# The last period of a fused attention kernel written apart: six subtracts on VectorE, one layer moved inwards, one split in two

**Trace summary.** One profiled execution on the slowest core, in us unless ns is written; L12 is line 12 of the kernel. 1 busy time (PEld: TensorE's weight loads), 2 busy tenths in 40 slices (PEclk: granted clock), 3 DMA queues, 4 the chain that ended last, 5 costly groups with the idle time before them and its releaser, 6 DMA issues.

```text
span 2180.4 us, 32336 instructions
## 1 busy us (share of the span) xinstructions
PE 2100.7 (96%) x9260; PEld 1589.0 (73%) x9260; DVE 1705.1 (78%) x2354; ACT 1797.2 (82%) x2653; POOL 1727.5 (79%) x967
## 2 busy tenths in 40 slices
PE   7999999999999999999998999999999999999996
PEld 6867777777777777777776777777777777777763
DVE  2367788887888887878886787787788888888883
ACT  3467888888889888889887888888888888888884
POOL 3367779877779877779876789777789788888885
PEclk9999999999999999999999999999999999999999
DMA  5111221223442222221433212222334211111111
GB/s 179 59 48 49 96 79 63 85 66 106 149 140 75 86 66 87 95 79 63 134 120 131 96 57 76 70 91 87 102 119 134 75 49 49 48 48 48 48 58 39
DMA packets 109827, 182.41 MB, mean 84 GB/s; under 512 B 12624, under 2 KB 32080, under 8 KB 109776
## 3 DMA queue, kind: packets, MB, share of 16 engines
q1 hardware_dynamic: 109776, 181.72, 25.3%
HBM read 108.27 MB, written 73.40 MB: 83 GB/s over the span
## 4 chain that ended last, share of the span: by engine, by line
PE 86%; DVE 5%; issue 4%; ACT 3%; POOL 2%; DMA 0%; ACTq 0%; DVEq 0%; POOLq 0%; SPq 0%
PE s_ps L379 10%; PE pv_ps L417 9%; PE s_ps L380 9%; PE s_ps L381 9%; PE pv_ps L379 7%; PE pv_ps L380 7%; PE pv_ps L381 7%; PE w_ps L397 4%; PE w_ps L379 3%; PE w_ps L380 3%; PE w_ps L381 3%; PE s_ps L435 3%; PE p_ps L422 2%; PE w_ps L422 2%; DVE sum_sb L867 1%
## 5 line engine op out<-in xcount | busy, mean ns | idle before, releaser
L767 POOL TENSOR_TENSOR s_sb<-s_sb,max_all 128x1024 f32<-128x1024 f32 x480 | 1146.1, 2404 | 0.0
L596 ACT ACTIVATE s_sb<-s_ps 128x1024 f32<-128x1024 f32 x512 | 526.2, 1028 | 118.0 <-PE s_ps L381 69.6
L847 DVE TENSOR_TENSOR max_sb<-s_ps,max_sb 128x1024 f32<-128x1024 f32 x480 | 584.9, 1218 | 48.4 <-ACT s_sb L596 43.3
L379 PE MATMUL s_ps<-q_hi,k_lo 128*128 128x512 f32 x1024 | 469.5, 458 | 32.1 <-DVE max_sb L844 22.7
L870 DVE TENSOR_TENSOR sum_sb<-p_ps,sum_sb 128x512 f32<-128x512 f32 x704 | 479.8, 682 | 0.0
L622 ACT ACTIVATE p_ps<-s_sb 128x512 f32<-128x512 f32 x768 | 435.6, 591 | 0.0
L755 POOL TENSOR_TENSOR nat_sum<-odd_nat,nat_sum 128x512 f32<-128x512 f32 x224 | 291.9, 1303 | 143.9 <-ACT odd_nat L626 143.9
L380 PE MATMUL s_ps<-q_lo,k_hi 128*128 128x512 f32 x1024 | 403.6, 394 | 0.0
L381 PE MATMUL s_ps<-q_hi,k_hi 128*128 128x512 f32 x1024 | 403.6, 394 | 0.0
L862 DVE TENSOR_TENSOR even_lo<-p_ps,even_hi 128x512 fp32r<-128x512 f32 x512 | 349.9, 683 | 48.3 <-ACT p_ps L622 48.3
L379 PEld LDWEIGHTS s_ps<-q_hi,k_lo 128*128 128x128 f32 x1024 | 193.6, 189 | 115.8 <-DVE max_sb L844 36.0
(11 more groups left out here) (124 smaller groups left out, 3210.4 us busy)
## 6 DMA issues: line engine op xcount, KB each, us to landing
x_raw<-in_x_dram SPq DMA_DIRECT2D x220, 256.0 KB, 4.1
out_dram<-x_raw SPq DMA_DIRECT2D x124, 256.0 KB, 2.4
s_sb<-in_x_dram SPq DMA_DIRECT2D x9, 1024.0 KB, 9.2
q_hi_scratch<-stage_hi SPq DMA_DIRECT2D x31, 256.0 KB, 2.0
q_lo_scratch<-stage_lo SPq DMA_DIRECT2D x31, 256.0 KB, 2.3
q_hi<-q_hi_scratch SPq DMA_DIRECT2D x31, 256.0 KB, 3.1
q_lo<-q_lo_scratch SPq DMA_DIRECT2D x31, 256.0 KB, 3.4
k_hi_scratch<-stage_hi SPq DMA_DIRECT2D x24, 256.0 KB, 2.0
```

Of the source, the lines that this page charges most:

```text
L379: pe.matmul(o, a_lo, b_hi, start=start, stop=False)
L596: act.activation(s_sb[:, p, :, :], s_ps[:, p % 2, :, :], ACT.Copy).then_inc(s_saved, 1)
L767: pool.tensor_tensor(s_sb[:, p, :, :], s_sb[:, p, :, :], max_all[:, None, :].broadcast_to([P, 2, QC]), ALU.subtract)\
L847: dve.tensor_tensor(max_sb[:, :, :], s_ps[:, p % 2, :, :], max_sb[:, :, :], ALU.max)\
```

**Old kernel.**

| | before |
|---|---|
| time, median of 3 | 2175.79 us (2175.72 to 2178.47) |
| profiled execution, its own time | 2182.24 us |
| profiled execution, span | 2180.4 us |
| PE busy | 2100.7 us (96%) |
| ACT busy | 1797.2 us (82%) |
| GpSimd (POOL) busy | 1727.5 us (79%) |
| DVE busy | 1705.1 us (78%) |

**Computes.**

```python
q = jnp.einsum('oc,bcn->bon', wq, xf) + bq[:, None]      # k and v alike; x is 4 x 512 x 64 x 64
energy = jnp.einsum('bci,bcj->bij', q, k)                # 128 channels, 4096 x 4096
attn = jax.nn.softmax(energy, axis=-1)
out = jnp.einsum('bcj,bij->bci', v, attn)
out = jnp.einsum('oc,bcn->bon', wo, out) + bo[:, None] + x
out2 = jnp.einsum('bhwij,ijk->bhwik', xr, wc)            # four groups of 128 channels of out
return jax.nn.gelu(out + out2, approximate=False)
```

**Patch.** In the last period DVE subtracts the maximum for pairs 2, 4, 6, 10, 12 and 14 (reading the broadcast maximum from PSUM), two pairs ahead of its use; GpSimd subtracts the other ten. The second layer of the chunk before runs on TensorE after the values of pair 8, into banks that the period has free, and its input is loaded at the period's start; its gelus stay behind the exponentials on ACT. The last chunk's second layer is split: its x parts are issued around the column sums and the broadcast of the reciprocals, the split products follow when the attention output is there. The low part of the last attention output is taken by DVE instead of GpSimd. The loops of GpSimd end one period earlier and its last period is written out.

```diff
-        y_last_ps = [s_ps[:, c % 2, c // 2, :] for c in range(CT)]
+        y2_ps = [s_ps[:, 0, 0, :], s_ps[:, 0, 1, :], w_ps[:, :], s_ps[:, 1, 0, :]]
+        y_last_ps = [s_ps[:, 1, 1, :], p_ps[:, 0, :], p_ps[:, 1, :], s_ps[:, 0, 0, :]]
+        sumc_last_ps = s_ps[:, 0, 1, 0:PT]
+        sumb_last_ps = w_ps[:, :]
...
+        Y_LAST_AT = 8
+        DVE_SUBS = (2, 4, 6, 10, 12, 14)
+        POOL_SUBS = tuple(p for p in range(PAIRS) if p not in DVE_SUBS)
...
-                    if g and p == Y_LOAD_AT:
+                    if g and p == (Y_LOAD_AT if g < G - 1 else 0):
                         load_xy(g - 1, project)
...
+            def layer2_x(m, c):
+                pe.matmul(y_last_ps[c], M_sb[:, c, :], x_last[:, c, :], start=True, stop=False)
+
+            def last_period(g):
+                for p in range(PAIRS):
+                    if p == 0:
+                        pe.wait_ge(a_done, g)
+                    values(p, g)
+                    if p == Y_LAST_AT:
+                        pe.wait_ge(a_lo_done, g)
+                        pe.wait_ge(rsum_saved, g)
+                        pe.wait_ge(y_saved, START + CT * (g - 1))
+                        for c in range(CT):
+                            pe.wait_ge(xy_loaded[c], 16 * g)
+                            layer2(c, g - 1, x_raw, y2_ps[c])
+                pe.wait_ge(x_last_loaded, 16)
+                pe.wait_ge(dve_sub_done, len(DVE_SUBS))
+                layer2_x(g, 0)
+                pe.wait_ge(sums_done, TILES * (g + 1))
+                layer2_x(g, 1)
+                pe.wait_ge(y_saved, START + CT * (g - 1) + 2)
+                sum_columns(g, sumc_last_ps)
+                layer2_x(g, 2)
+                pe.wait_ge(y_saved, START + CT * (g - 1) + 3)
+                sum_broadcast(g, sumb_last_ps)
+                pe.wait_ge(y_saved, START + CT * (g - 1) + 1)
+                layer2_x(g, 3)
+                pe.wait_ge(a_lo_done, g + 1)
+                for c in range(CT):
+                    split_product(y_last_ps[c], woM_lo[:, c, :], woM_hi[:, c, :], a_lo[:, :], a_hi[:, :],
+                                  start=False, stop=True).then_inc(y_ready, 1)
...
-            period(G - 1, ahead=False, project=False)
-            pe.wait_ge(x_last_loaded, 16)
-            pe.wait_ge(a_lo_done, G)
-            for c in range(CT):
-                layer2(c, G - 1, x_last, y_last_ps[c])
+            last_period(G - 1)
...
+                if not ahead:
+                    for c in range(CT):
+                        layer2(c, g - 1, x_raw, y2_ps[c])
+                    return
...
                 for p in range(PAIRS):
-                    if p == 0:
+                    if last and p in DVE_SUBS:
+                        pass
+                    elif p == 0:
...
-            with pool.Fori(G - CHUNKS, G) as g:
+            with pool.Fori(G - CHUNKS, G - 1) as g:
                 period(g, project=False)
-            split_a(G - 1)
+            period(G - 1, project=False, last=True)
...
+            def subtract(p):
+                dve.tensor_tensor(s_sb[:, p, :, :], s_sb[:, p, :, :],
+                                  maxb_ps[:, None, :].broadcast_to([P, 2, QC]), ALU.subtract)\
+                   .then_inc(dve_sub_done, 1)
+
             def period(g, first=False, ahead=True, project=True):
                 n = g + CHUNKS
+                if not ahead:
+                    dve.wait_ge(maxb_saved, g + 1)
                 for p in range(PAIRS):
+                    if not ahead and p + 2 in DVE_SUBS:
+                        subtract(p + 2)
...
             period(G - 1, ahead=False, project=False)
+            dve.wait_ge(a_hi_done, G)
+            dve.tensor_tensor(a_lo[:, :], rsum_all[:, :], a_hi[:, :].bitcast(fp32), ALU.subtract)\
+               .then_inc(a_lo_done, 1)
```

More of the change, by code:

```diff
@@ L164, in attention_conv_kernel @@
         first_sub_done = sem("first_sub_done")
+        dve_sub_done = sem("dve_sub_done")
         sub_done = sem("sub_done")
@@ L441, in max_broadcast, with sum_columns, sum_broadcast @@
                 broadcast_column(maxb_ps, max_col).then_inc(maxb_ready, 1)
-            def sum_columns(g):
+            def sum_columns(g, to=sumc_ps):
                 pe.wait_ge(total_done, g + 1)
                 for k in range(PT):
-                    mm = pe.matmul(sumc_ps[:, k:k + 1], sum_sb[:, 0, k * P:(k + 1) * P], ones[:, :],
+                    mm = pe.matmul(to[:, k:k + 1], sum_sb[:, 0, k * P:(k + 1) * P], ones[:, :],
                                    start=True, stop=True)
                 mm.then_inc(sumc_ready, 1)
-            def sum_broadcast(g):
+            def sum_broadcast(g, to=sumb_ps):
                 pe.wait_ge(rcol_done, g + 1)
-                broadcast_column(sumb_ps, rsum_col).then_inc(sumb_ready, 1)
+                broadcast_column(to, rsum_col).then_inc(sumb_ready, 1)
             def period(g, first=False, ahead=True, project=True, new_k=None, new_v=None):
@@ L493, in period @@
                             project_q(c, n, w_ps[:, :])
-                if not ahead:
-                    values(LAST, g)
                 if y:
@@ L596, in save, with exp_hi @@
                 act.activation(s_sb[:, p, :, :], s_ps[:, p % 2, :, :], ACT.Copy).then_inc(s_saved, 1)
-            def exp_hi(p, g, first):
+            def exp_hi(p, g, first, last=False):
                 if p == 0:
@@ L606, in exp_hi @@
                         sum_copy(g - 1)
-                act.wait_ge(sub_done, PAIRS * g + p + 1)
+                if last and p in DVE_SUBS:
+                    act.wait_ge(dve_sub_done, DVE_SUBS.index(p) + 1)
+                elif last:
+                    act.wait_ge(sub_done, PAIRS * g + POOL_SUBS.index(p) + 1)
+                else:
+                    act.wait_ge(sub_done, PAIRS * g + p + 1)
                 if p == 0:
@@ L634, in max_copy, with sum_copy @@
                 act.activation(max_all[:, :], maxb_ps, ACT.Copy).then_inc(maxb_saved, 1)
-            def sum_copy(g):
+            def sum_copy(g, of=sumb_ps):
                 act.wait_ge(sumb_ready, g + 1)
-                act.activation(rsum_all[:, :], sumb_ps, ACT.Copy).then_inc(rsum_saved, 1)
+                act.activation(rsum_all[:, :], of, ACT.Copy).then_inc(rsum_saved, 1)
             def split_a(g):
@@ L646, in period @@
                 y = not first
-                exp_hi(0, g, first)
+                exp_hi(0, g, first, not ahead)
                 for p in range(PAIRS):
@@ L656, in period @@
                         save(p, g + 1)
-                    exp_hi(p + 1, g, first)
+                    exp_hi(p + 1, g, first, not ahead)
                     if p == 0 and y:
@@ L681, in period @@
                         layer2(c, g - 1, x_raw, y_ps[c])
-                if ahead:
-                    max_copy(g + 1)
+                max_copy(g + 1)
                 if y:
                     layer2(CT - 1, g - 1, x_raw, y_ps[CT - 1])
-                if ahead:
-                    act.activation(warm[:, :], ones[:, :], ACT.Exp)
+                act.activation(warm[:, :], ones[:, :], ACT.Exp)
             act.wait_ge(b_loaded, 16 * 3)
@@ L723, in _ @@
             period(G - 1, ahead=False, project=False)
-            sum_copy(G - 1)
+            sum_copy(G - 1, sumb_last_ps)
             split_a(G - 1)
@@ L756, in native_sum, with period @@
                         .then_inc(natsum_done, 1)
-            def period(g, first=False, project=True):
+            def period(g, first=False, project=True, last=False):
                 n = g + CHUNKS
@@ L882, in total, with reciprocal @@
                    .then_inc(total_done, 1)
-            def reciprocal(g):
+            def reciprocal(g, of):
                 dve.wait_ge(sumc_ready, g + 1)
-                dve.reciprocal(rsum_col[:, :], sumc_ps).then_inc(rcol_done, 1)
+                dve.reciprocal(rsum_col[:, :], of).then_inc(rcol_done, 1)
             def normalise(g, first):
@@ L915, in period @@
                 total(g)
-                reciprocal(g)
+                reciprocal(g, sumc_ps if ahead else sumc_last_ps)
                 normalise(g, first)
```

**Predicted.** The prediction took DVE and its ping-pong with ACT to limit the pair loop, ending about where it did; tail savings of 5.1, about 0.5 and 4.7 us, about 10 in sum, gave 2175.8 - 10 = 2165.8 us, range 2161 to 2170.5.

**After the run.** The kernel needs nearly the same time, 0.43% less.

The changed kernel takes 2170.8 us (median of 8 runs, 2168.86 to 2171.89). The kernel before, run beside it, takes 2180.3 us (median of 8, 2175.72 to 2185.05). The ratio is 0.9957, with a 95% interval of 0.9945 to 0.9969: 9.5 us faster. The profiled execution has a span of 2169.6 us, 10.8 us less than that of before.

A forecast was written before the change was run, and what follows sets the result against it.

The forecast's parts named there:

- Where the gain comes from: Last period: the pair loop ends about where it did, last running sum at 2155.25; the gain of about 10 us follows it.
- The subtracts on DVE: Pair loop: six of sixteen subtracts free GpSimd of about 14 us and cost DVE about 7 us.
- a stall at the block: Middle of the pair loop: four layer-2 products on TensorE delay pair 9's values, which pair 11's exponentials need; about 4 us.
- The estimate of 1218 ns for one: Time of one DVE subtract, taken from the running max of the same shape with one PSUM operand.
- the other way that the prediction feared: Subtracts and block add in full, TensorE at lower clock: loop ends 13 us later, about 2179 us; chance of slower 0.02.
- From the last sum to the reciprocal: Tail without the four layer-2 products: two additions and column sums take about 3.2 us instead of 8.3, 5.1 us less.
- From the reciprocal to the last layer: Up to the last product's start, 4.9 us before: DVE's low part saves about 0.5 us, less a wait behind one x part.
- the last products: TensorE's last layer, 2168.47 to 2177.17 before: without its x parts 4 us, so 4.7 us less.
- the sum of 10: Total gain forecast for the tail, from the savings before the reciprocal, behind it and in the last layer: about 10 us.
- the base: Time of the kernel before that the forecast started from: 2175.8 us, less 10 gives 2165.8 us.

**Why the prediction was nearly right about the change and off by 5 us in the time.**

- **Where the gain comes from: right.** The prediction let the pair loop end where it ended and took about 10 us from behind the last running sum. In the traces the last period is 10.64 us shorter, 10.36 of them behind the last running sum (25.15 to 14.79 us) and 0.28 in the loop (49.14 to 48.86). Timed, the kernel takes 2170.8 us beside 2180.3 for the kernel before, 9.5 less.
- **The main cause: the four layer-2 products of the chunk ahead no longer stand between the last running sum and the column sums, which the reciprocal waits for.** They are 6.22 us of TensorE. With GpSimd subtracting all pairs, moving only this block from behind pair 15 to behind pair 8 shortened the tail from 21.04 to 14.78 us and left the loop at 49.2; timed, the two kernels took 2176.33 and 2170.61 us (on two chips; the kernel before took 2181.04 and 2181.8 beside them). The rest of the gain, 4.1 us, is there with the block at its old place and all subtracts on GpSimd (70.19 us for the period against 74.29): the x parts ahead of the wait, and the low part on DVE, 0.69 us where GpSimd took 1.26. The low part was not tried alone. The x parts were: put back behind the wait in the changed kernel, they made the tail 3.98 us longer, 2.26 us of the last layer's time being the lower clock.
- **The subtracts on DVE: worth nothing here, as forecast, and worth 5 us elsewhere.** The forecast was that six subtracts on DVE and a stall at the block leave the loop as long as it was. The estimate of 1218 ns for one came out at 1210. With all subtracts back on GpSimd the loop took 49.22 us and the kernel 2170.61. They did relieve the loop: with the block behind pair 15 it fell from 49.15 to 44.09 us when DVE took six. But the block behind pair 8 holds up the values of pair 9; ACT's exponentials of pair 11 wait 5.73 us for them and DVE 4.69 (estimated: about 4). The loop paced by GpSimd hid that wait, since GpSimd kept subtracting through it: there the block behind pair 8 cost 0.07 us of the loop. The loop freed by DVE's subtracts paid 4.77. So the two parts of the change cancelled, and the other way that the prediction feared, both adding in full to the loop, did not come about. Cut into eight pieces behind the odd pairs, the same block cost nothing: the loop took 44.08 us and the kernel 2165.79.
- **The sizes of the tail.** From the last sum to the reciprocal about 3.2 us were forecast and 3.82 measured: two x parts stand in front of the column sums, which start 1.4 us after DVE has the total (2157.64 against 2156.27). From the reciprocal to the last layer 0.5 us less was forecast, 0.28 measured. For the last products the forecast was 4 us and they took 3.07, with the granted clock at 1.00; where it fell on the way, in the kernel with the block behind pair 15 and six subtracts on DVE, the same products took 4.6. The misses of 0.6 and 0.2 us on one side and 0.9 on the other nearly cancel, and that the sum of 10 holds so closely is in part luck.
- **The step that failed: the base.** The last line of the sum was 2175.8 - 10. The 2175.8 is the median of three runs that lay within 2.75 us of each other, while the profiled execution of the same kernel had taken 2182.24. Five further runs took 2179.59 to 2185.05, and the median of all eight is 2180.3; two later sets of 12 and 14 runs have medians of 2181.8 and 2181.04. So the base was 4.5 us too low. From 2180.3 the same sum gives 2170.3, beside the measured 2170.8. The prediction names uncertainties of the gain and none of the base, though the profiled execution, 6.45 us above the median, had shown that the kernel's own level was not known to better than a few us. That gap is not what a profile adds: the span of 2180.4 us is shorter than that execution's own time, and the 2182.24 us lie inside the range of the later timed runs. Why the first three runs lay lower stays open; the last section shows where executions of this kernel come to differ.

**What to carry to other kernels.**

Independent work on an engine that feeds a loop of several engines can be free in pieces where one block is not: in the loop with six subtracts on DVE the same 6.22 us cost 4.8 us behind pair 8 and none in eight pieces. In the loop that GpSimd paced even the one block cost only 0.07 us. Relieving the engine that paces a stage paid here only where the same change put no new hold into that stage (5.1 us without a block in the loop, 0.4 with it), so each part is to be tried without the other. And a forecast of a time needs a range for the base as well as for the difference; three close runs are no such range when another execution of the same kernel lies 6 us away.

**What the runs showed of the hardware.**

**TensorE's clock behind short pauses.** Stretches of the tail with busy times of PE, PEld, DVE, ACT, POOL, then the granted clock, DMA share and GB/s. The kernel before:

```profile
2165.00:2168.40 3.40, 0.00 (x0) 0.00 (x0) 0.69 (x1) 1.23 (x2) 1.26 (x1) 0.69 0.01 4
2168.40:2172.40 4.00, 3.93 (x6) 2.17 (x7) 0.00 (x0) 0.56 (x1) 0.00 (x0) 0.50 0.00 0
```

The kernel after:

```profile
2161.20:2163.20 2.00, 0.11 (x1) 0.00 (x0) 1.30 (x2) 0.63 (x1) 0.00 (x0) 1.00 0.00 0
2163.20:2166.40 3.20, 3.06 (x12) 2.17 (x12) 0.00 (x0) 2.11 (x4) 0.00 (x0) 1.00 0.18 70
```

With the x parts late:

```profile
2156.80:2159.60 2.80, 0.00 (x0) 0.00 (x0) 1.39 (x2) 1.23 (x2) 0.00 (x0) 0.53 0.09 34
2159.60:2163.60 4.00, 3.93 (x6) 2.16 (x7) 0.00 (x0) 0.57 (x1) 0.00 (x0) 0.50 0.00 0
```

With the block behind pair 15 and six subtracts on DVE:

```profile
2164.60:2167.00 2.40, 2.36 (x8) 1.89 (x9) 0.00 (x0) 0.90 (x2) 0.00 (x0) 0.72 0.00 0
```

After pauses of 3.51 us (before) and 2.89 us (x parts late) TensorE worked at half its clock, 1.2 GHz, for some 4 us, and the first x part took 2.05 and 2.04 us instead of 1.02. After the pause of 1.94 us in the changed kernel the clock stayed at 1.00. The Trainium skill, "TensorE: Matmul & The Clock Gate", section "Part 1: The HAM clock gate", says that the gate has two levels, 1.2 and 2.4 GHz, and follows how busy the array has been; the trace agrees with 0.50 and 1.00. What was not expected: with the block behind pair 15 and six subtracts on DVE the pause was 1.94 us as well, and the clock fell about 1 us into the products (a mean of 0.72), so that they took 4.6 us instead of 3.07; with the block in pieces and GpSimd subtracting, likewise (4.34 us). With the block behind pair 15 and GpSimd subtracting it did not fall. So 1.5 us of the tail hang on something that these runs do not settle, and in the profiled executions the difference of 3.6 us between the two kernels with the block behind pair 15 understates the 5.06 us that the subtracts took from the loop.

**An add that waits for GpSimd.** DVE's and GpSimd's timelines of the kernel before:

```profile
2155.29 1.11 DVE L875 TENSOR_TENSOR sum_sb<-sum_sb 128x512 f32<-128x512 f32 x1
```

```profile
2154.56 1.29 POOL L755 TENSOR_TENSOR nat_sum<-odd_nat,nat_sum 128x512 f32<-128x512 f32 x1 [0.59 <-ACT odd_nat L626]
```

DVE's addition of the two halves of the sum reads two tiles in SBUF. It took 1.11 us before, where its first 0.56 us lay beside GpSimd's last addition (2154.56 to 2155.85), and 0.69 us after, where only its first 0.12 us did; 1.10 us in all three kernels in which GpSimd subtracts every pair. The Trainium skill, "SBUF — State Buffer", section "SBUF: two separate sides", says that a DVE instruction with two SBUF inputs and a GpSimd instruction that reads SBUF lock each other out; the trace agrees in direction, though the addition grew by 0.42 us and not by the whole 0.56. DVE's subtracts take their maximum from PSUM, and neither side grew: 1210 ns for DVE's and 2379 for GpSimd's.

**The way to the last period varies, and so does the clock on it.** In eight profiled executions the period's maximum copy began at 2103.78 to 2106.11 us, behind the same code. That is as large as some differences between these kernels. Nearly all of it arises early: from the copy near 125 us to the one near 257 us the way took 129.60 to 132.18 us, and from there to the last copy 1848.44 to 1848.98. In the stretch from 130 to 140 us TensorE's granted clock was 0.66 in the kernel before, which took longest (132.18), 0.83 in five kernels (130.50 to 130.90), and 1.00 in the two others (129.60 and 130.46). Just ahead of it TensorE had paused for 2.42 us in the kernel before and 2.43 in the kernel with the x parts late, which kept its clock. So equal code with equal pauses got unlike clocks here too, and what decides it stays open. The timed runs point the same way: of the 26 later runs of the kernel before, the eight with a mean granted clock of 0.993 or 0.994 have a median of 2179.4 us, the 18 at 0.991 or 0.992 one of 2181.9.
